# Graph attention on one core: column scores by direct products, XW and four row blocks later, 14 dummy products in front of the first slot

**Profile.** One profiled execution on the slowest core, in us unless ns is written; L12 is line 12 of the kernel. 1 busy time (PEld: TensorE's weight loads), 2 busy tenths in 40 slices (PEclk: granted clock), 3 DMA queues, 4 the chain that ended last, 5 costly groups with the idle time before them and its releaser, 6 DMA issues.

```text
span 323.8 us, 6184 instructions
## 1 busy us (share of the span) xinstructions
PE 306.2 (95%) x2235; PEld 223.2 (69%) x2237; DVE 219.3 (68%) x326; ACT 185.4 (57%) x286; POOL 104.7 (32%) x111
## 2 busy tenths in 40 slices
PE   8999978773999998999999999999999999999996
PEld 4899965571633432566666666467777779999996
DVE  5779989950353469999999983799999887010101
ACT  1639987253621166999999951179999776000000
POOL 2010012237246567855888633435400000000000
PEclk9999999996999999999999999999999999999999
DMA  8999899999999757439989985100343366430112
GB/s 252 409 408 420 331 400 404 310 303 378 393 413 367 256 198 271 165 118 358 318 305 321 371 275 184 35 10 17 120 133 130 128 186 211 142 120 0 34 35 64
DMA packets 29611, 75.22 MB, mean 232 GB/s; under 512 B 6506, under 2 KB 13068, under 8 KB 28428
## 3 DMA queue, kind: packets, MB, share of 16 engines
q1 hardware_dynamic: 19588, 56.19, 47.7%
q0 software_dynamic: 9728, 18.37, 16.5%
q10 hardware_dynamic: 264, 0.26, 0.2%
HBM read 71.89 MB, written 19.15 MB: 281 GB/s over the span
## 4 chain that ended last, share of the span: by engine, by line
PE 87%; DMA 5%; DVE 4%; ACT 2%; issue 1%; DVEq 0%; POOLq 0%; ACTq 0%
PE ps L618 33%; PE ps L650 18%; PE ps L630 18%; PE ps L432 6%; PE ps L561 5%; DMA ring<-adj_t,slot_idx 2%; DMA adj_t<-den_now 2%; PE ps L449 2%; DVE big L1025 2%; ACT big L690 1%; PE ps L503 1%; PE ps L496 1%; PE ps L442 1%; PE ps L520 1%; PE ps L476 1%
## 5 line engine op out<-in xcount | busy, mean ns | idle before, releaser
L618 PE MATMUL ps<-ring,den_now 128*128 128x512 f32 x256 | 121.4, 606 | 8.1 <-DMA ring<-adj_t,slot_idx 6.2
L1025 DVE SCALAR_TENSOR_TENSOR big<-big,goes_on,ps 128x1024 f32 x64 | 81.7, 1277 | 45.1 <-PE ps L618 44.6
L394 POOL DMA_INDIRECT ring<-adj_t,slot_idx x64 | 76.6, 1197 | 71.1 <-PE ps L618 44.6
L618 PEld LDWEIGHTS ps<-ring,den_now 128*128 128x128 f32 x256 | 44.9, 192 | 55.4 <-issue 52.7
L630 PEld LDWEIGHTS ps<-table,big 128*128 128x128 f32 x512 | 61.7, 192 | 12.9 <-issue 12.7
L630 PE MATMUL ps<-table,big 128*128 128x128 f32 x512 | 62.2, 275 | 0.0
L650 PEld LDWEIGHTS ps<-row_bc,big 128*128 128x128 f32 x512 | 59.3, 192 | 2.9 <-issue 2.9
L650 PE MATMUL ps<-row_bc,big 128*128 128x128 f32 x512 | 60.6, 275 | 0.0
L768 ACT ACTIVATE den_now<-reg_w,slot_np,slot_gp 128x128 f32 x64 | 30.5, 487 | 27.9 <-PE ps L618 21.9
L782 ACT ACTIVATE reg_sq<-big 128x1024 f32<-128x1024 f32 x32 | 33.5, 1048 | 17.2 <-DVE big L1025 12.2
L1036 DVE SCALAR_TENSOR_TENSOR reg_n<-row_bc,w_inv,big 128x1024 f32<-128x1024 f32 x32 | 41.0, 1283 | 1.6
(11 more groups left out here) (185 smaller groups left out, 171.2 us busy)
## 6 DMA issues: line engine op xcount, KB each, us to landing
adj_t<-big SPq DMA_DIRECT2D x16, 1024.0 KB, 11.7
big<-adj_t SPq DMA_DIRECT2D x32, 512.0 KB, 4.8
big<-in_adj SPq DMA_DIRECT2D x12, 1024.0 KB, 13.7
ring<-in_adj SPq DMA_DIRECT2D x4, 1024.0 KB, 19.3
reg_w<-in_x SPq DMA_DIRECT2D x2, 512.0 KB, 4.6
ring<-adj_t,slot_idx POOLq DMA_INDIRECT x64, 5.5
xw_dram<-table SPq DMA_DIRECT2D x1, 1024.0 KB, 14.9
row_bc<-s_line_dram SPq DMA_DIRECT2D x1, 1024.0 KB, 17.7
```

The lines of the kernel that those rows point to most:

```text
L394: nc.gpsimd.indirect_dma_start(out=half_slots[k], out_offset=None, in_=adj_t[h], in_offset=bass.IndirectOffsetOnAxis(ap=slot_idx[:, s:s + ...
L618: nc.tensor.matmul(ps[:, b + c, :], den_now[:, k, :], half_slots[k][:, c * CH:(c + 1) * CH], start=True, stop=True).then_inc(num_done, 1)
L1025: V.scalar_tensor_tensor(out=part, in0=part, scalar=goes_on[:, s:s + 1], in1=ps[:, b:b + HC, :].rearrange("p b n -> p (b n)"), op0=ALU.mul ...
```

**Old kernel.**

| what | before |
|---|---|
| three timed runs, median (lowest to highest) | 325.13 us (324.63 to 326.06) |
| the profiled execution, its own time | 325.61 us |
| its span in the profile | 323.8 us |
| granted TensorE clock, mean | 0.989 |
| TensorE busy | 306.2 us (95%) |
| VectorE busy | 219.3 us (68%) |
| ScalarE busy | 185.4 us (57%) |
| HBM read / written | 71.89 MB / 19.15 MB |

**Computes.**

```python
h = jnp.maximum(_layernorm(x, axis=-1), 0.0)        # x: 2048 x 128
XW = jnp.matmul(h, W)                               # W: 128 x 128
s_col = jnp.matmul(XW, a[0, :f])
s_row = jnp.matmul(XW, a[0, f:])
Z1 = leaky_relu(s_row[:, None] + s_col[None, :], negative_slope=0.01)
den = jnp.exp(Z1)
num = jnp.matmul(A, den)                            # A = adj: 2048 x 2048, float32
att = jnp.where(num != 0, den / jnp.where(num != 0, num, 1.0), 0.0)
out = x + jnp.matmul(A, jnp.matmul(att, XW))
```

**Modification.** The layer norm's division by the standard deviation moves in front of the transposes of h. The column scores are then spread to all partitions by four products of 512 columns, with the weight column repeated, and turned back to one column per tile by one-element-wide transposes; the row scores are 16 one-column products. XW, in four groups, comes after row blocks 1 and 2, and is copied by ScalarE. The loop ahead of the ranks turns row blocks 0 to 9 in place of 0 to 11; 10 and 11 are turned before the first slot, and 12 to 15 at slots 1, 4, 6 and 8, loaded later and into other buffers. Two multiplications go from VectorE to GpSimd. In front of the first slot TensorE waits for the copies of row block 11 and makes 14 products of ones with ones.

```diff
-    COUNTS_AFTER = {3: (0,), 4: (1,), 5: (2,), 6: (3,), 7: (4, 5), 8: (6,), 9: (7, 8), 10: (9, 10),
-                    11: (11, 12, 13, 14, 15)}
-    EXPS_AFTER = 9
+    COUNTS_AFTER = {3: (0, 1), 4: (2,), 5: (3,), 6: (4, 5), 7: (6, 7), 8: (8, 9, 10), 9: (11, 12, 13, 14, 15)}
+    EXPS_AFTER = 8
...
-    H1_TURN = {0: T - 2, 1: T - 1}
-    ROW_EXP_AT = 13
-    H1_CARRIES = {3 + k: (2 * k, 2 * k + 1) for k in range(T // 2)}
-    H1_CARRIES_AT = 11
+    H1_TURN = {1: T - 4, 4: T - 3, 6: T - 2, 8: T - 1}
+    ROW_EXP_AT = 14
+    H1_CARRIES = {9 + k: range(T * k // 7, T * (k + 1) // 7) for k in range(7)}
+    H1_CARRIES_AT = 16
...
+        late_rows = [row_bc[:, :], table.rearrange("p t f -> p (t f)"), reg_sq[:, :], row_bc[:, :]]
...
-            for r in range(T - RING, T):
-                load_row(r)
...
+            sp.wait_ge(xw_sb, C)
+            sp.dma_start(xw_dram.rearrange("(p t) f -> p t f", t=T), table[:, :, :]).then_inc(xw_stored, 16)
+            sp.wait_ge(pick_s_done, 1)
+            load_row(T - 4)
             sp.wait_ge(w_stored, 16)
             sp.wait_ge(node_done, 1)
             sp.dma_start(w_bc[:, N // 2:N], w_line_dram[:, N // 2:N].broadcast_to((P, N // 2))).then_inc(w_loaded, 16)
-            sp.wait_ge(xw_sb, XW_BANKS)
-            sp.dma_start(xw_dram.rearrange("(t p) f -> p t f", p=P), table[:, :, 0:FO]).then_inc(xw_stored, 16)
+            sp.wait_ge(xw_stored, 16)
+            load_row(T - 3)
+            sp.wait_ge(num_done, 1)
+            load_row(T - 2)
+            sp.wait_ge(adj_turned, (T - 3) * C)
+            load_row(T - 1)
             sp.wait_ge(s_stored, 16)
+            sp.wait_ge(adj_turned, T * C)
             sp.dma_start(row_bc[:, :], s_line_dram.broadcast_to((P, N))).then_inc(row_loaded, 16)
...
-                sp.wait_ge(num_done, (3 * k + 4) * HC)
+                sp.wait_ge(num_done, (2 * k + 10) * HC)
                 store_piece(1, k)
...
+            for g, sem_sb, n in ((0, h_sb, 1), (2, act_h_sb, 1), (1, h_sb, 2), (3, act_h_sb, 2)):
+                pe.wait_ge(sem_sb, n)
+                nc.tensor.matmul(ps[:, g, :], w_aug[:, FO:FO + 1].broadcast_to((P, P)), h_t[:, g * G:(g + 1) * G, :],
+                                 start=True, stop=True).then_inc(col_done, 1)
+
+            for g, sem_sb, n in ((0, col_sb, 1), (2, act_col_sb, 1), (1, col_sb, 2), (3, act_col_sb, 2)):
+                pe.wait_ge(sem_sb, n)
+                for t in range(g * G, (g + 1) * G):
+                    last = nc.tensor.transpose(ps[:, 2 if g else 0, t:t + 1], col_bc[0:1, t * P:(t + 1) * P],
+                                               ident[0:1, 0:1])
+                last.then_inc(c_turned, 1)
...
-            for g in range(2):
-                turn_group(1, g)
-            pe.wait_ge(nat_ok, 1)
-            for c in range(C):
-                spread(c_nat, c, (c + 2) % C, col_done)
-            for g in range(2, C):
-                turn_group(1, g)
+            turn_adj(1)
+            xw_group(0)
+            xw_group(1)
             turn_adj(2)
+            xw_group(2)
+            xw_group(3)
...
-            keep_warm(2, 7)
+            keep_warm(2, 10)
+            pe.wait_ge(shift_ok, 2)
             pe.wait_ge(bound_in_ok, 1)
             nc.tensor.matmul(ps[:, 1, 0:T], ones[:], bound_in, start=True, stop=True).then_inc(bound_done, 1)
-            keep_warm(2, 8)
+            turn_adj(T - 6)
...
-            turn_adj(T - 4)
...
-            turn_adj(T - 3)
+            turn_adj(T - 5)
             pe.wait_ge(w_line_ok, 1)
+            pe.wait_ge(adj_sb, (T - 4) * C)
+            for _ in range(14):
+                nc.tensor.matmul(ps[:, C, 0:P], ones[:], ones[:], start=True, stop=True)
...
             dve.wait_ge(var_ok, T + 1)
-            V.tensor_scalar(minus_mean, mean_var[:, :, 0], -1.0, None, ALU.mult).then_inc(mean_ok, 1)
+            dve.wait_ge(std_ok, 1)
+            link(V.reciprocal(rstd, std))
+            V.scalar_tensor_tensor(out=minus_mean, in0=mean_var[:, :, 0], scalar=-1.0, in1=rstd, op0=ALU.mult,
+                                   op1=ALU.mult).then_inc(mean_ok, 1)
```

More of the change, by code:

```diff
@@ L168, in build_gnn @@
         prow = sb("prow", [P, 1])
+        prow_row = sb("prow_row", [P, 1])
         row_flag = sb("row_flag", [P, 4])
@@ L275, in load_row @@
                 else:
-                    sp.dma_start(big[:, :, r * P:(r + 1) * P], rows.rearrange("p (t k) -> p t k", k=P)).then_inc(
-                        ld_late[r % RING], 16)
+                    sp.dma_start(late_rows[r % RING], rows).then_inc(ld_late[r % RING], 16)
             for r in range(T - RING):
@@ L366, in _ @@
             pool.wait_ge(w_part_ok, 4)
+            pool.wait_ge(exps_ok, 2)
+            pool.wait_ge(member_ok, 1)
+            nc.gpsimd.tensor_tensor(carry_w[:, :, T:2 * T], member_ext[:, :, 0:T],
+                                    p_nat[:].unsqueeze(2).broadcast_to((P, T, T)), ALU.mult).then_inc(p_weights_ok, 1)
             pool.wait_ge(hit_ok, 1)
@@ L371, in _ @@
                                         ALU.mult).then_inc(sort_in_ok, 1)
+            pool.wait_ge(pick_ok, 1)
+            nc.gpsimd.tensor_tensor(pick_node[:, :, 0:S], in_step, tile_skip[:].unsqueeze(2).broadcast_to((P, T, S)),
+                                    ALU.mult).then_inc(pick_tile_ok, 1)
             pool.wait_ge(lo_hot_ok, 1)
             nc.gpsimd.tensor_tensor(node_in[:, 0, :, :], wide[:, 0:T, :],
[L374 removed]
+                                    prow_row[:].unsqueeze(2).broadcast_to((P, T, T)), ALU.mult).then_inc(node_in_ok, 1)
             nc.gpsimd.tensor_tensor(node_in[:, 1, :, :], wide[:, 0:T, :],
[L376 removed]
+                                    iota_step[:, 0:T].unsqueeze(2).broadcast_to((P, T, T)), ALU.mult).then_inc(node_in_ok, 1)
             def gather_xw(J):
                 nc.gpsimd.indirect_dma_start(
[L380 removed]
+                    out=table[:, J, :], out_offset=None, in_=xw_dram,
                     in_offset=bass.IndirectOffsetOnAxis(ap=node_sorted[:, J:J + 1], axis=0)).then_inc(xw_gathered[J // 2], 16)
@@ L405, in _ @@
                     pool.wait_ge(xw_stored, 16)
+                    pool.wait_ge(adj_turned, (T - 2) * C)
                     pool.wait_ge(node_sorted_ok, 1)
@@ L441, in keep_warm @@
                 for _ in range(n):
-                    nc.tensor.matmul(ps[:, bank, :], zeros[:, 0:P], zeros[:], start=True, stop=True)
+                    nc.tensor.matmul(ps[:, bank, 0:2 * P], zeros[:, 0:P], zeros[:, 0:2 * P], start=True, stop=True)
             def keep_warm_tiled(n):
@@ L453, in _ @@
             pe.wait_ge(zeros_ok, 2)
-            keep_warm(3, 4)
+            keep_warm(3, 8)
             keep_warm_tiled(8)
@@ L461, in _ @@
             nc.tensor.transpose(ps[:, 1, 0:2], a_in, ident[0:2, 0:2]).then_inc(w_turned, 1)
-            keep_warm(3, 7)
+            keep_warm(3, 14)
             turn_adj(0)
@@ L479, in _ @@
             pe.wait_ge(wa_sb, 1)
-            for t in range(T):
[L481 to L499, removed]
+            for g, sem_sb, n in ((0, h_sb, 1), (2, act_h_sb, 1), (1, h_sb, 2), (3, act_h_sb, 2)):
+                pe.wait_ge(sem_sb, n)
+                nc.tensor.matmul(ps[:, g, :], w_aug[:, FO:FO + 1].broadcast_to((P, P)), h_t[:, g * G:(g + 1) * G, :],
+                                 start=True, stop=True).then_inc(col_done, 1)
@@ new lines, in _ @@
+            for g, sem_sb, n in ((0, col_sb, 1), (2, act_col_sb, 1), (1, col_sb, 2), (3, act_col_sb, 2)):
[4 more added lines that the diff above has]
+                last.then_inc(c_turned, 1)
+            for t in range(T):
+                last = nc.tensor.matmul(ps[:, 3, t:t + 1], h_t[:, t, :], w_aug[:, FO + 1:FO + 2], start=True, stop=True,
+                                        skip_group_check=True)
@@ new lines, in _, with xw_group @@
+            last.then_inc(s_done, 1)
+            def xw_group(g):
+                if g == 1:
+                    pe.wait_ge(nat_ok, 2)
+                if g == 2:
+                    pe.wait_ge(s_nat_ok, 1)
+                if g == 3:
+                    pe.wait_ge(xw_sb, 1)
+                for k in range(G):
+                    last = nc.tensor.matmul(ps[:, (1, 2, 3, 1)[g], k * P:(k + 1) * P], h_t[:, g * G + k, :],
+                                            w_aug[:, 0:FO], start=True, stop=True, skip_group_check=True)
+                last.then_inc(xw_done, 1)
@@ L528, in _ @@
             pe.wait_ge(max_ok, 1)
+            pe.wait_ge(xw_sb, C)
             nc.tensor.matmul(ps[:, 1, 0:1], ones[0:1, :], top[:], start=True, stop=True)
@@ L532, in _ @@
                 count_later(t)
-            for r in range(4, T - RING):
+            for r in range(4, T - 6):
                 turn_adj(r)
@@ L567, in _ @@
             pe.wait_ge(adj_sb, T // 2 * C)
-            pe.wait_ge(weights_ok, 2)
+            pe.wait_ge(weights_ok, 1)
+            pe.wait_ge(p_weights_ok, 1)
             pe.wait_ge(rank_ok, 1)
@@ L578, in _ @@
```

(85 more changed lines are left out.)

46 lines of the change are left out of this document (19 added, 27 removed).

**Outcome.** New time over old: 1.020, so slower.

The changed kernel takes 332.0 us (329.2 to 332.6, four runs) against 324.9 us (324.4 to 326.1, four runs) of the kernel before: a ratio of 1.020, with a 95% interval from 1.013 to 1.026. It is 7 us slower.

What follows compares the result with a forecast made beforehand. TensorE was taken to set the time from the first slot on, a serial chain before it. 325.1 - 4.8 - 2.2 + 3.6 = 321.7 us, put at 321.3 us for possibly shorter DMA waits; range 317.0 to 325.6 us.

Steps and rivals of the forecast that it cites:

- the first slot to begin 4.8 us earlier: Serial chain ahead of the slots: first slot near 73 us instead of 77.75 us, minus 4.8 us.
- the clock to give 2.2 us: TensorE at slot 0 and the next transposes: dummies in front avoid the slow start after idling, minus 2.2 us.
- two more row blocks turned among the slots to cost 3.6 us: Slots, where TensorE is the limit: row blocks 12 and 13 turned there, 2 x 1.8 us, plus 3.6 us.
- The ranks were to come 5 to 6 us earlier: Ahead of the slots: earlier counts and no 1.44 us wait before the last count bring ranks 5 to 6 us earlier.
- the gathers were to be ready 7 us or more earlier: Before slot 0: earlier ranks, and carry store and first gather free of late row loads, 7 us or more earlier.
- The counts were to begin about 4 us earlier: VectorE's comparison counts, before at 23.4 us behind XW and the spreading, start about 4 us earlier with direct scores.
- The dummies were to become the last link: Before slot 0: 14 dummies, waiting for row block 11's copies, come last; 3 us at full clock, some 5 after idling.
- The way to a slower kernel that the prediction named: Late row blocks arrive after their slots, TensorE waits some 2 us at each of four: about 329 us; slower given 0.13.

**Why the prediction was wrong.**

The prediction said 321.3 us, in a range from 317.0 to 325.6 us; 332.0 us were measured. It took the first slot to begin 4.8 us earlier, the clock to give 2.2 us, and two more row blocks turned among the slots to cost 3.6 us. The last two terms came as forecast. The term that failed is the first: slot 0 began at 80.6 us, not near 73 us but 2.9 us later than before. Two steps under it failed. The ranks were to come 5 to 6 us earlier and came 1.7 us later, because the new score work fills TensorE's queue; and the gathers were to be ready 7 us or more earlier and landed later, because the loads that were moved away from one place came to stand beside them.

The main cause of the slower kernel is the second: the first gathers land late, crowded by the loads of the late row blocks (12 to 15). With only an eighth of those loads' bytes moved, the kernel took 328.8 us, 3.2 us less; with the old scores already put back (scores and XW computed as in the kernel before), the same cut took it from 330.5 to 326.5 us, 4.0 us less. The longer front comes next: the old scores alone gave 1.5 us, and 2.3 us where the gathers were clear. Both together gave 5.5 of the 7.1 us; the 4.0 and the 2.3 us are clear of the noise, the 1.5 us alone are not. The 1.5 us that are left agree with what the two turned row blocks cost less what the clock gives, 3.5 - 2.1 us.

The account of the span, 323.8 to 330.5 us: slot 0 begins 2.9 us later; the second slot waits 1.8 us for its gather; two more turned row blocks add 2 x 1.75 = 3.5 us; slot 0 and the transposes behind it run at the full clock and give back 1.8 + 0.3 us. That makes 6.1 of 6.7 us. Of the other 0.6 us, 0.4 us are longer waits for VectorE near slots 16 to 20 (2.3 instead of 1.9 us in all); the rest was not traced.

Point by point:

- The counts were to begin about 4 us earlier. They began 5 us earlier (18.45 against 23.40 us). Right, and worth nothing: VectorE then stood still for 7.75 us.
- With two row blocks fewer in the loop the ranks were to come 5 to 6 us earlier. This step failed. The last term of the ranks was computed at 49.6 us instead of 47.8 us. With the old scores put back it came at 46.1 us: fewer row blocks in the loop, without the new scores, are worth 1.7 us and not 5 to 6. The new scores cost 3.4 us more. The forecast looked at VectorE's start and not at TensorE's queue, which runs in order. Between the transposes of h and row block 2 it held XW (3.58 us), the spreading (3.81 us) and row block 1; now it holds the column products (3.46), their turning (1.08), the row scores (4.27), row block 1 and the first half of XW (2.76), and behind row block 2 the other half (1.79). That is 13.4 instead of 7.4 us, and row block 1 takes 3.52 instead of 1.75 us: together the 7.8 us by which row block 7 is late (44.04 against 36.27 us).
- Why the new products are dear: the one product of 130 columns gave XW and both scores for one load of each tile of h; the row scores now load every tile again for one column. With the row scores put between the transposes, at the full clock, eight records of one column took 0.79 us, 99 ns each, where the 32 records of 130 columns had taken 3.58 us, 112 ns each: one column costs nearly as much as 130. The Trainium skill, page "TensorE: Matmul & The Clock Gate", section "LDWEIGHTS (loading the stationary operand)", gives a load as its columns divided by 1.2, in ns; that is an estimate of 107 ns for 128 columns. The 99 ns a record agree with it to within a tenth. In the changed kernel the 32 records took 4.27 us, in part at the low clock.
- The clock in the front was not in the forecast at all. Behind the one-wide work it fell to its lower level from 21.3 to 28.2 us, with TensorE never idle. That the one-wide work lets it fall is inferred: in the kernel before, and in two with the old scores put back, the clock stays at 1.00 in that stretch. Against the pace of the same instructions at the full clock that costs 1.8 us in row block 1, 1.0 us in XW and 1.1 us in the row scores. With the row scores spread between the transposes the kernel took 328.9 us, 3.1 us less, although the clock still fell for some 2.7 us. It also goes with the kernel's spread: of its four runs the one with a mean clock of 0.995 took 329.2 us, those at 0.979 to 0.985 took 331.7 to 332.6 us.
- Since the late loads start later, the gathers were to be ready 7 us or more earlier. With row block 7 late, the first half's stores were issued at 44.85 instead of 37.08 us, and the DMA engines stood nearly idle from 36 to 46 us. Before, the 4 MB of late row blocks were issued from 45.8 to 65.3 us and ran for the most part ahead of the first gather (issued at 69.7 us), while the places were still being worked out. Now the XW store, two late blocks and half of w are issued from 66.9 to 72.2 us, around the first gather at 70.7 us. The median gather of that stretch lands after 14.5 instead of 8.5 us; with an eighth of the late loads, 7.7 us. The Trainium skill, page "DMA: Bandwidth & Descriptors", section "Queues, rings and completion order", says that each DMA engine takes turns between the queues that have work; by that rule, the trace agrees: from 74 to 78 us GpSimd's queue moved 1.43 MB before, beside 0.11 MB of the queue of the direct loads, and 0.57 MB after, beside 0.69 MB. The late stores are not what put the loads there: with the old scores put back alone the stores began at 38.8 us, and the two late blocks were still issued at 67.0 and 69.4 us, behind a first gather at 64.5 us, with a median landing of 15.2 us.
- Even with the old scores put back alone, which brought slot 0 to 76.9 us, the kernel took 330.5 us: two later slots then waited 1.8 us each, for which the profile names no releaser; that it is for gathers is inferred, and with an eighth of the late loads the waits are gone. What is won in the front can be lost again in the crowd.
- Two row blocks more among the slots were to cost 3.6 us. Right. Each takes 1.75 us on the chain, and with three in four transposes of two blocks left out the slots' part was 2.5 us shorter.
- The dummies were to become the last link, and the clock to give 2 us. They took 3.36 us at the full clock, ended at 79.9 us and the gather came 0.75 us later, so they were nearly the last link; with the gathers clear they were the last link. Slot 0 did take 1.96 instead of 3.75 us. But without the 14 dummies, and the wait in front of them, the kernel took 332.5 us, the same: what a slow slot 0 costs, the second slot would otherwise spend in waiting. They pay only where the gathers are on time.
- The way to a slower kernel that the prediction named, late row blocks arriving after their slots (329 us), was near in size but not in kind. No transpose waited for a late block; the slots waited for the gathers that ran beside those loads.

What stays open: what the late stores cost by themselves was not told apart from the late ranks; and loading the late blocks as before, with the new scores, took 336.4 us, 4.4 us more; in that kernel a small store was also stuck behind the loads, and the two were not told apart.

**What to carry to other kernels.**

An engine's queue runs in order, so ask of every piece that is moved what stands behind it: work put ahead of row block 7 delayed 8 MB of stores by 7.8 us and the ranks by 1.7 us, though the counts on VectorE began 5 us earlier. The loads that moved while the addresses of the gathers were still being worked out stood on no link of the chain of waits in the kernel before, and the same bytes beside the first gathers cost 3 to 4 us here; before moving loads, look at the DMA share of the stretch they leave and of the one they enter. Splitting one wide product into narrow ones pays the weight loads again; here the clock fell behind them as well.

**What the runs showed of the hardware.**

- TensorE's granted clock fell from 2.4 to 1.2 GHz in a stretch that the profile shows fully busy, behind one-column products and one-element turnings; with the wide products in their place it stayed at 1.00. When it fell and how long it stayed low differed between profiled executions whose front has the same instructions: 21.3 to 28.2 us in the changed kernel, 21.9 to 25.3 us with two blocks transposed by a quarter, 19.7 to 30.0 us with an eighth of the late loads.
- A float32 product of one column took 99 ns a record at the full clock, while a transpose of 128 columns took 110 ns (1.75 us for 16).
- A gather of 128 rows of 1024 columns on GpSimd's queue landed after a median of 7.7 us with an eighth of the late loads beside it, and after 14.5 us with all of them.
